# Counting the scores above a threshold on VectorE instead of GpSimd, with an earlier flag matmul and hinted loops

## The diff under test

GpSimd's `a_above` with its half-sums is gone. VectorE does the eight compares itself, two after each of the first four steps of the third slot, each with its count accumulated into `above`; the rank follows in that slot and the test for `bad` in the fourth. The flag matmul writes to bank 7 instead of bank 6 and stands ahead of the last scores of the period on TensorE. The rounds of the exact search become a loop, so the branch that is skipped holds fewer instructions. All loops over periods and clips are made with a hint on the back edge.

```diff
--- before.py
+++ after.py
@@ -102,7 +102,7 @@
 
     body(0, 0, True, False)
     body(1, 1, False, False)
-    with eng.Fori(2, B - 2, 2) as i:
+    with eng.bass.Fori(2, B - 2, 2, engines=bass.OrderedEngineSet([eng.engine]), hint_back_edge=True) as i:
         body(i, 0, False, False)
         body(i + 1, 1, False, False)
     body(B - 2, 0, False, False)
@@ -235,7 +235,6 @@
         signs = own([P, 3, UT], late)
         miss, width, span, inverse = (own([P, 3 * UT], late) for _ in range(4))
         above = own([P, UT], late)
-        halfsum = own([P, UT * N // 4], late).bitcast(mybir.dt.bfloat16).rearrange("p (t n) -> p t n", t=UT)
         way = own([P, UT], late)
         off = own([P, 3, UT], late)
         picked = own([P, 2, 16], late)
@@ -339,7 +338,6 @@
         xu_set = [sem("xu_set0"), sem("xu_set1")]
         glu_set, u_set, gc_set = sem("glu_set"), sem("u_set"), sem("gc_set")
         qz_set, pads_set = sem("qz_set"), sem("pads_set")
-        mk_set, halfsum_set = sem("mk_set"), sem("halfsum_set")
         gelu_set = sem("gelu_set")
         hid_set = [sem("hid_set0"), sem("hid_set1")]
         down_ps = [sem("down_ps0"), sem("down_ps1")]
@@ -431,7 +429,6 @@
 
                 n = u[3]
                 pool.wait_ge(qk_set, n + 1)
-                ge(pool, halfsum_set, n - 4)
                 ge(pool, s_ps, UH * (n - 1))
                 if isinstance(n, int) and n == 0:
                     pool.wait_ge(pads_set, 1)
@@ -443,32 +440,7 @@
 
             a_pad(unit(0, 0, 0, 0))
 
-            def carry():
-
-                pool.tensor_tensor(carrier[0:1, 3:4], carrier[0:1, 2:3], carrier[0:1, 2:3], ALU.add)
-
-            def a_above(u):
-
-                n, ub = u[3:]
-                m = n_par(u)
-                padded = n + 5
-                pool.wait_ge(qz_set, min(padded, UNITS) if isinstance(n, int) else padded)
-                pool.wait_ge(step_set, n + 3)
-                ge(pool, p_set, UH * (n - 1))
-                ge(pool, halfsum_set, n)
-                carry()
-                for t in range(UT):
-                    ins = pool.tensor_scalar(mk[:, m, t, :], s_sb[:, ub, t, 0:N],
-                                             thr[:, (m + 4) % 2, 3, t:t + 1], None, ALU.is_ge)
-                ins.then_inc(mk_set, 1)
-                pool.wait_ge(mk_set, n + 1)
-                ge(pool, bad_set, n)
-                pool.tensor_tensor(halfsum, mk[:, m, :, 0:N // 2], mk[:, m, :, N // 2:N],
-                                   ALU.add).then_inc(halfsum_set, 1)
-
             def a_period(b, g, p):
-                if unit(b, g, p, 4):
-                    a_above(unit(b, g, p, 4))
                 if unit(b, g, p, -1):
                     a_pad(unit(b, g, p, -1))
 
@@ -611,7 +583,7 @@
                 pe.wait_ge(bad_set, n + 1)
                 ge(pe, bad_read, n)
 
-                pe.matmul(bank[6][0:1, 2 * N:2 * N + 1], bad[:], ones_col[0:P, :],
+                pe.matmul(bank[7][0:1, 2 * C:2 * C + 1], bad[:], ones_col[0:P, :],
                           start=True, stop=True).then_inc(bad_ps, 1)
 
             def a_pt(u, s):
@@ -670,7 +642,12 @@
                     if was[0]:
                         a_pt(*was)
                     if g == 2 and s == 3 and has(b - 2):
+                        read = 3 * b + 2 - 4
+                        pe.wait_ge(bad_read, min(read, UNITS) if isinstance(b, int) else read)
                         a_proj(b - 2)
+                    if s == 3 and unit(b, g, p, 4):
+                        ge(pe, h_set["A"], b - 2)
+                        a_flag(3 * b + g - 4)
                     if new:
                         a_scores(new, s)
                     if s == 1 and after:
@@ -683,17 +660,13 @@
                     if g == 2 and s == 0 and has(b):
                         a_v(b, p)
                     if g == 2 and s == 1 and has(b - 2):
-                        read = 3 * b + 2 - 4
-                        pe.wait_ge(bad_read, min(read, UNITS) if isinstance(b, int) else read)
                         o_transpose(0, b - 2, bank[6])
-                    if s == 3 and unit(b, g, p, 4):
-                        a_flag(3 * b + g - 4)
 
             periods(pe, a_period)
             a_pt(unit(B + 1, 1, 1, 5), UH - 1)
             a_pv(unit(B + 1, 1, 1, 5), UH - 1)
+            o_transpose(0, B - 1, bank[6])
             pe.wait_ge(bad_read, UNITS)
-            o_transpose(0, B - 1, bank[6])
             a_proj(B - 1)
 
 
@@ -1290,10 +1263,14 @@
                 m = n_par(u)
                 mid = (WINDOW - 1) / 2.0
 
-                def number():
-                    dv.wait_ge(halfsum_set, n + 1)
-                    carry(6)
-                    short.mark(dv.tensor_reduce(above, halfsum, AX.X, ALU.add))
+                def numbers(two):
+                    if two == 0:
+                        dv.wait_ge(step_set, n + 3)
+                        carry(6)
+                    for t in (2 * two, 2 * two + 1):
+                        short.mark(dv.tensor_scalar(mk[:, m, t, :], s_sb[:, ub, t, 0:N],
+                                                    thr[:, (m + 4) % 2, 3, t:t + 1], None, ALU.is_ge, ALU.add,
+                                                    accum_out=above[:, t:t + 1]))
 
                 def ranks():
                     short.wait()
@@ -1313,13 +1290,13 @@
                     dv.tensor_scalar(bad[:], off[:, 2, 0:1], (WINDOW / 2) ** 2, None,
                                      ALU.is_ge).then_inc(bad_set, 1)
 
-                return number, ranks, squares, farthest, outside
+                return [lambda two=two: numbers(two) for two in range(4)], (ranks, squares, farthest, outside)
 
             def a_flag(u):
 
                 n = u[3]
                 dv.wait_ge(bad_ps, n + 1)
-                dv.tensor_copy(badi[:], bank[6][0:1, 2 * N:2 * N + 1]).then_inc(bad_read, 1)
+                dv.tensor_copy(badi[:], bank[7][0:1, 2 * C:2 * C + 1]).then_inc(bad_read, 1)
 
             def a_full(u):
 
@@ -1334,10 +1311,12 @@
                     with dv.Fori(0, UT) as t:
                         full.start()
                         full.link(dv.tensor_copy(work[:, 0, :], s_sb[:, ub, bass.ds(t, 1), 0:N]))
-                        for r in range(ROUNDS):
+                        with dv.Fori(0, ROUNDS - 1):
+                            full.start()
                             full.link(dv.max(m8[:], work[:, 0, :]))
-                            if r < ROUNDS - 1:
-                                full.link(dv.match_replace(work[:, 0, :], m8[:], work[:, 0, :], -BIG))
+                            full.link(dv.match_replace(work[:, 0, :], m8[:], work[:, 0, :], -BIG))
+                        full.start()
+                        full.link(dv.max(m8[:], work[:, 0, :]))
 
                         at = (TOPK - 1) % 8
                         full.link(dv.tensor_scalar(mk[:, m, bass.ds(t, 1), :].rearrange("p o n -> p (o n)"),
@@ -1420,7 +1399,7 @@
                 old, new, last = unit(b, g, p, 5), unit(b, g, p, 1), unit(b, g, p, 4)
                 sides, move, spans, ratios, widths, stepped = a_steps(b, g, p)
                 start = a_start(new) if new else idle
-                rank_of = a_rank(last) if last else idle
+                count, (ranks, squares, farthest, outside) = a_rank(last) if last else (idle, idle[:4])
                 if old:
                     a_full(old)
                 sides()
@@ -1428,10 +1407,10 @@
                 if g == 2 and has(b - 2):
                     divide(0, b - 2, bank[5], pv_ps, 12 * (b - 1))
                 a_top(old, 1, start)
-                a_top(old, 2, rank_of)
+                a_top(old, 2, (count[0], count[1], count[2], count[3], ranks))
                 if g == 0 and has(b + 1):
                     normalise(0, b + 1, 1 - p)
-                a_top(old, 3, idle)
+                a_top(old, 3, (squares, farthest, outside, nothing, nothing))
                 if last:
                     a_flag(last)
                 if g == 2 and has(b - 2):
```

## The computation

```python
qkv = (x @ w_qkv).reshape(B, N, 3, HEADS, HEAD_DIM)
qkv = jnp.transpose(qkv, (2, 0, 3, 1, 4))
q, k, v = (qkv[0], qkv[1], qkv[2])
attn = jnp.einsum('bhnd,bhmd->bhnm', q, k) * SCALE
kth = jax.lax.top_k(attn, TOPK)[0][..., -1:]
attn = jnp.where(attn >= kth, attn, -jnp.inf)
attn = jax.nn.softmax(attn, axis=-1)
out = jnp.einsum('bhnm,bhmd->bhnd', attn, v)
out = jnp.transpose(out, (0, 2, 1, 3)).reshape(B, N, C)
return out @ w_proj + b_proj
```

## Where the time went without the edit

| | before |
|---|---|
| median of 3 runs | 2836.16 us (2834.51 to 2839.56) |
| profiled execution | 2835.78 us, span 2834.0 us |
| busy PE, PEld | 2251.7 us (79%), 1893.4 us (67%) |
| busy DVE | 1809.2 us (64%) |
| busy ACT | 1347.3 us (48%) |
| busy POOL | 742.2 us (26%) |

### Its profile

How to read it: one execution, slowest core, us unless ns; L and a number is a source line. 1 busy time by engine, 2 the same in 40 slices (tenths; PEclk the granted TensorE clock), 3 DMA queues, 4 the chain that set the end, 5 groups by cost and what they waited for, 6 DMA issues and landing times. The chain is left out here.

```text
span 2834.0 us, 41038 instructions
## 1 busy us (share of the span) xinstructions
PE 2251.7 (79%) x11650; PEld 1893.4 (67%) x11650; DVE 1809.2 (64%) x6540; ACT 1347.3 (48%) x3978; POOL 742.2 (26%) x929
## 2 busy tenths in 40 slices
PE   7656676666666666666469999999999899999999
PEld 3446565556556555655457777777888678888888
DVE  3378888888888878898756666664444333433333
ACT  1587687776767767777322232321111122222222
POOL 0144344343444534443402212210000011111110
PEclk9877676776767666776559999999999899999999
DMA  4000000000000000000020000000000000000000
GB/s 107 1 1 1 2 1 1 1 1 1 1 1 1 1 1 1 1 1 1 1 68 1 1 0 0 0 1 1 0 0 0 1 4 7 6 6 6 6 6 9
DMA packets 8941, 17.45 MB, mean 6 GB/s; under 512 B 1910, under 2 KB 7772, under 8 KB 8284
## 3 DMA queue, kind: packets, MB, share of 16 engines
q1 hardware_dynamic: 5920, 12.28, 1.6%
q10 hardware_dynamic: 2848, 3.46, 0.4%
HBM read 12.27 MB, written 3.07 MB: 5 GB/s over the span
## 5 line engine op out<-in xcount | busy, mean ns | idle before, releaser
L967 ACT ACTIVATE late<-arena,late 125x250 bf16<-125x250 f32 x1152 | 562.9, 498 | 133.6 <-DVE late L1282 133.6
L624 PE MATMUL bank<-w_ident,late 125*125 125x125 f32 x768 | 200.6, 406 | 388.2 <-DVE late L1389 387.5
L624 PEld LDWEIGHTS bank<-w_ident,late 125*125 125x125 f32 x768 | 153.9, 281 | 407.4 <-DVE late L1389 404.9
L1511 DVE TENSOR_TENSOR pair<-pair,arena 128x500 f32<-128x500 f32 x192 | 172.7, 905 | 354.8 <-PE bank L758 297.8
L461 POOL TENSOR_SCALAR pair<-arena,late 125x250 bf16<-125x250 f32 x384 | 370.1, 978 | 0.0
L638 PEld LDWEIGHTS bank<-vaug,late 125*125 125x125 f32 x1536 | 265.1, 251 | 99.4 <-ACT late L977 85.1
L604 PE MATMUL bank<-late 128*125 128x251 f32 x768 | 296.5, 529 | 21.5 <-POOL late L441 18.1
L638 PE MATMUL bank<-vaug,late 125*125 125x17 f32 x1536 | 253.6, 302 | 58.1 <-ACT late L977 58.0
L758 PE MATMUL bank<-late,pair 128*125 128x192 f32 x1536 | 274.8, 332 | 0.0
L758 PEld LDWEIGHTS bank<-late,pair 128*125 128x125 f32 x1536 | 246.6, 187 | 30.5 <-issue 21.9
L1062 ACT ACTIVATE pair<-bank 128x500 f32<-128x500 f32 x192 | 104.0, 585 | 293.6 <-PE bank L736 282.4
(11 more groups left out here) (173 smaller groups left out, 4786.1 us busy)
## 6 DMA issues: line engine op xcount, KB each, us to landing
out_h<-osb ACTq DMA_DIRECT2D x16, 187.5 KB
late<-in_d SPq DMA_DIRECT2D x1, 2304.0 KB, 13.6
arena<-in_frames SPq DMA_DIRECT2D x1, 1562.5 KB
late<-in_d SPq DMA_DIRECT2D x1, 1536.0 KB, 6.6
w_b_d<-in_b_d SPq DMA_DIRECT2D x1, 1152.0 KB
w_a_qk<-in_a_qk SPq DMA_DIRECT2D x1, 768.0 KB
w_b_g<-in_b_g SPq DMA_DIRECT2D x1, 768.0 KB
w_b_u<-in_b_u SPq DMA_DIRECT2D x1, 768.0 KB
```

The source lines that it names most:

```text
L624: ins = pe.transpose(bank[4][0:P, kh * N + half * P:kh * N + half * P + P], p_sb[:, s % 2, half, kh * P:kh * P + P], ident[0:P, 0:P])
L967: ins = sc.activation(junk[:, t, :], s_sb[:, ub, t, 0:N], ACT.Sign, bias=thr[:, (n_par(u) + k + 1) % 2, k, t:t + 1], scale=-1.0, accum_out ...
L1511: dv.tensor_tensor(hid[:, s % 2, :, :], gl[:, s % 2, :, :], c, ALU.mult).then_inc(hid_set[1], 1)
```

## Timing with the edit

The kernel now needs 3.1% less time.

| | before | after |
|---|---|---|
| median | 2836.65 us (2834.51 to 2839.56, 4 runs) | 2748.49 us (2744.32 to 2749.30, 4 runs) |
| ratio, 95% interval | | 0.9686 (0.9669 to 0.9702) |
| profiled execution, its span | 2835.78 us, 2834.0 us | 2747.71 us, 2745.9 us |
| busy DVE / POOL | 1809.2 / 742.2 us | 1849.6 / 258.6 us |

The four runs before are the three of the first table and one more. All of the gain comes from the attention stage: VectorE's last product of scores and probabilities ends at 1437.8 us before and at 1344.2 us after, 93.6 us earlier. Some 5 us of that are lost again behind it, most of them in the second block: the first addition of the last stage's output starts at 2330.0 us before and at 2241.6 us after, 88.4 us earlier, and from there to the end of the span it takes 504 us in both.

A forecast was written before the change was run, and what follows sets the result against it. VectorE was taken to pace the attention stage, about 27 us a period. Savings of 1.0 us over 48 periods, some 48 us, less 8 us taken back, gave 40 us: 2796 us, 8 in 10 between 2750 and 2842.

The forecast's parts named there:

- What the counted compares cost: VectorE, attention stage: eight compares with accumulated counts, 0.40 us each, 3.2 us a period, at most 3.9.
- What goes with GpSimd's count: VectorE, attention stage: the wait for GpSimd's compares and half-sum goes, 1.5 us a period, and the reduction, 1.19.
- The early flag: Flag matmul ahead of the last scores: most of VectorE's wait for TensorE at the flag's read goes, 0.8 us a period.
- VectorE no longer shares time with GpSimd's writes, which gives perhaps 0.2: VectorE, attention stage: with the count off GpSimd, no time shared with its writes, perhaps 0.2 us gained a period.
- The jumps: Skipped exact branch and loop's back edge: shorter skipped body and hint may save 0.5 of 1.4 us idle a period.
- The 8 us that ScalarE and TensorE were to take back: ScalarE, idle only a quarter of the window, and TensorE, waiting for the flag before the scores, take back some 8 us.

## Looking back

### Why the prediction was wrong

The prediction gave 2796 us, a gain of 40 us with a range from 2750 to 2842; the kernel took 2748.49 us and gained 88. The direction and the engine were right: VectorE sets the pace of the attention stage, busy 172.7 of 200 us before and 190.2 after. The largest part of the gain is the earlier flag matmul (38 to 49 us); the largest part of the miss is two untouched VectorE instructions that GpSimd's count had been holding up. Numbers per period are of VectorE's time, one period being one unit of attention (27.30 us before, 25.33 after).

**What the counted compares cost** on VectorE was sized at 3.2 us a period. They take 3.13 us. Right.

**What goes with GpSimd's count** was the wait for the half-sum, sized at 1.5 us and measured at 1.51, and the reduction, sized at 1.19 and measured at 1.16. Right.

**The early flag** was sized at 0.8 us a period. The wait in the trace was 0.85 us, and it is all gone. The kernel before with only the hinted loops and the looped search took 2831.34 us, with the early flag added to them 2782.66 us, 49 us less; the changed kernel with the flag matmul alone put back at its old place and bank took 2786.82 us, 38 us more. This is the largest single share, and the mechanism was as forecast: the matmul over the flag stood behind the scores and the products with v, and VectorE, with its work done, waited for it before its next period. Its worth was sized somewhat low.

**The step that failed is the term "VectorE no longer shares time with GpSimd's writes, which gives perhaps 0.2".** It was mis-sized by about a factor of five, and it is not the writes. VectorE's product of scores, threshold and probabilities fell from 565 to 477 ns (eight a period) and its masking from 729 to 671 ns (four a period); together they give 0.98 us a period, some 47 us over 48 units by this estimate, against 0.2 us and 10. So this term alone was 0.78 us a period too low, of the 0.97 us by which the whole sum was too low (1.0 forecast, 1.97 measured); small operations that the prediction did not list gave another 0.3 us, and the jumps 0.16 us less than forecast. Both instructions read two tensors from SBUF. The cost was inside the duration of untouched instructions, where no column of idle time shows it. In the kernel before, a pair of products that takes 0.86 us took 2.47 us whenever GpSimd's half-sum began beside it, and ended 0.28 us after the half-sum did; that happened in 12 of 36 periods, 0.54 us a period. Three runs show the cause. With a half-sum of the same size put back on GpSimd as spare work, whose result nothing read and for which VectorE never stood idle, the changed kernel took 2822.91 us instead of 2748.49, 74 us more: there it fell on the product in every period. With fills of the same tiles in its place, behind the same waits, it took 2744.37 us. With the eight compares put back as spare work it took 2770.83 us, 22 us more, and the two groups together 0.39 us more a period. A fourth run shows what the move of the count is worth: with the count left on GpSimd but flag and jumps as in the change, the kernel took 2782.66 us, so the move gave 34 us, though the compares (3.13 us) cost VectorE more than the wait and the reduction that they replace (2.67 us). By these figures the move would have lost about half a microsecond a period without the release of those two instructions.

The Trainium skill, page "SBUF — State Buffer", section "Who interferes with whom", states that a VectorE instruction with two SBUF inputs contends with a GpSimd instruction that reads SBUF, not with one that only writes it, and that one with at most one SBUF input, outside certain fast modes, does not. The traces agree: 2.62 us instead of 0.86 us for the products beside the half-sum, 0.86 us beside a fill, and 404 to 409 ns for MAX8, with one input, in every kernel. The section calls what the two engines share "an exclusive lock"; beside the one long half-sum the product indeed waited until its end, while beside a run of short compares of 0.95 us each it took only 0.54 us on the mean.

**The jumps** were sized at 0.5 us a period. Inside the loop that is what they gave: the gaps of one turn of six periods fell from 9.4 to 6.4 us in sum, the back edge from about 3.1 to 0.97 us, the flag branch right behind it from 2.3 to 1.0 us, and the other five hardly at all. But at the first period behind the loop the changed kernel has a gap of 3.27 us where the kernel before has 0.62, so over 36 periods 0.34 us a period are left. Put alone into the kernel before, the hinted loops and the looped search moved it by 3 us (ratio 0.999, 0.998 to 0.9999), as part of the gain became a longer wait for the flag. What they are worth inside the full change was not tried, nor the hint without the looped search.

**The 8 us that ScalarE and TensorE were to take back** did not show in the attention stage. ScalarE's waits for the new threshold and for TensorE's results, 244 us in 37 periods before, were 209 us in 40 periods after, so it had slack left, and with TensorE's new wait for the flag ahead of the scores VectorE's read of the flag waits for nothing. Some 5 us were lost behind the stage, in the second block: the attention stage ended 93.6 us earlier and the last stage began 88.4 us earlier. Why is open.

In sum: one after the other, the jumps brought 3 us, the early flag 49 us and the count with the released instructions 34 us. Taken back from the changed kernel the flag was worth 38 us, so the shares depend somewhat on the order. They add up to 86 us because each is the step from one kernel to the next.

### What to carry to other kernels

When work leaves an engine, look at the durations of the untouched instructions on its neighbour, grouped by what ran beside them: a VectorE instruction with two SBUF tensors in, beside a GpSimd instruction that reads SBUF, can be longer by most of the length of the latter (here 1.6 to 1.8 us for a half-sum of 1.9 to 2.0), and none of it shows as idle time. A wait for another engine is not the whole price of handing it work. And a one-column matmul that a bottleneck engine waits for belongs ahead of long work in TensorE's queue: here that, with its move to another bank, was worth 38 to 49 us.

### What the runs showed of the hardware

- 1.9 us of GpSimd work per period, for which VectorE never stood idle, made the kernel 74 us slower; 2.7 us of fills at the same place cost nothing.
- The blocking goes by the kind of instruction: in the kernel with GpSimd's spare compares the masking took 729 ns on the mean instead of 671, while MAX8 stayed at 407 ns and the counted compare, one tensor in, at 459 ns.
- With the hint and the looped search, VectorE's gap at the back edge was 0.97 us instead of about 3.1 us, and at the flag branch right behind it 1.0 us instead of 2.3 us. The first flag branch behind the loop then cost 3.3 to 3.5 us instead of 0.62 us, once.
- The other branches past the exact search cost 0.6 to 1.0 us with 13 unrolled rounds in the skipped body, and 0.8 to 1.05 us in the loop of the changed kernel, whose skipped body has a loop of them.
